# One projection loop for q, k and v, through one ring of four PSUM buffers

### What is the reference?

```python
x = x + 0.5 * ffn(layernorm(x))     # 16 heads, the 4 best by a router; softmax attention
x = x + attn(layernorm(x))          # causal differential attention, 16 half-heads of 64
x = x + 0.5 * ffn(layernorm(x))

def attn(x):
    q = rope(rmsnorm((x @ Wq.T).reshape(B, T, 16, 64)))
    k = rope(rmsnorm((x @ Wk.T).reshape(B, T, 16, 64)))
    v = (x @ Wv.T).reshape(B, T, 8, 128)
    a = softmax(causal(q @ k.T / 8))             # one map for each half-head
    a = a[first halves] - lam * a[second halves]
    return (layernorm(a @ v) * (1 - LAMBDA_INIT)) @ Wproj.T
```

### Which lines change?

The projection is one loop of 48 units: q, k and v of a tile in turn, unit u into buffer u % 4. ScalarE casts v of a tile behind the Ln and Exp of that tile's norm, into one of two row buffers, and SyncE stores it behind q and k of that tile. The weights of k and v are loaded after the feed-forward values, and those of q, as before, after the feed-forward attention. So that the v weights can lie in wselg that early, the feed-forward output weights get a buffer of their own; qk_bf gives way to the second row buffer. In the diff the unchanged lines around the edits are cut.

```diff
...
         self.scr2 = self.scr12[:, D:2 * D]
-        self.qk_bf = sbuf("qk_bf", [128, D], BF16)
+        self.vprod2 = sbuf("vprod2", [128, 1032], BF16)
+        self.wo = sbuf("wo", [128, 2048], BF16)
         self.pt = sbuf("pt", [128, 2048], BF16)
...
         self.wsel = self.wselg[:, 0:6144]
-        self.wo = self.wselg[:, 6144:8192]
         self.zt = self.scr12.bitcast(BF16)
         self.qsel = self.qk_strm[:, 0:4096]
         self.ksel = self.qk_strm[:, 4096:8192]
-        self.ln_slots = (self.qk_bf[:, 0:D], self.pt[:, 0:D], self.pt[:, 1024:2048], self.vprod[:, 0:D])
+        self.v_rows = (self.vprod, self.vprod2)
+        self.ln_slots = (self.vprod2[:, 0:D], self.pt[:, 0:D], self.pt[:, 1024:2048], self.vprod[:, 0:D])
 
...
-        self.d_v = a("d_v")
+        self.d_v = [a(f"d_v{i}") for i in range(2)]
...
 
-    for u in range(2 * NT):
-        n = 32 * b + u
-        if u % 2 == 0:
-            tt = u // 2
+    weights = (k.big_b[:, 0:NC * D], k.big_b[:, NC * D:2 * NC * D], k.wselg)
+    t.wait_ge(k.d_aw[2], 16 * (b + 1))
+    for u in range(3 * NT):
+        tt, w = u // 3, u % 3
+        if w == 0:
             t.wait_ge(k.d_ln[tt % 4], 16 * (4 * (3 * b + 1) + tt // 4 + 1))
         if u >= 4:
-            t.wait_ge(k.ap_sq, n - 3)
-        project(u // 2, k.big_b[:, (u % 2) * NC * D:(u % 2 + 1) * NC * D], k.pwide[u % 4]).then_inc(k.ap, 1)
-    t.wait_ge(k.d_aw[2], 16 * (b + 1))
-    for tt in range(NT):
-        if tt < 4:
-            t.wait_ge(k.ap_sq, 32 * b + 29 + tt)
-        else:
-            t.wait_ge(k.av_ev, 16 * b + tt - 3)
-        project(tt, k.wselg, k.pwide[tt % 4]).then_inc(k.av, 1)
+            before, kind = (u - 4) // 3, (u - 4) % 3
+            if kind == 2:
+                t.wait_ge(k.av_ev, 16 * b + before + 1)
+            else:
+                t.wait_ge(k.ap_sq, 32 * b + 2 * before + kind + 1)
+        project(tt, weights[w], k.pwide[u % 4]).then_inc(k.av if w == 2 else k.ap, 1)
     t.wait_ge(k.av_ev, 16 * (b + 1))
...
             n = 32 * b + 2 * tt + w
-            pw = k.pwide[(2 * tt + w) % 4]
+            pw = k.pwide[(3 * tt + w) % 4]
             if n >= 4:
...
         s.activation(out=k.qkrstd, in_=st[:, 256:288], func=AF.Exp, scale=-0.5)._wait_ge(*c.at).then_inc(*c.on(k.ap_rs))
-    vp = k.vprod[:, 0:1032].rearrange("p (h c) -> p h c", h=NH)[:, :, 0:128]
-    s.wait_ge(k.av_ones, b + 1)
-    for tt in range(NT):
-        n = 16 * b + tt
-        if n:
-            s.wait_ge(k.d_v, 16 * n)
-        s.copy(vp, k.pwide[tt % 4].rearrange("p (h c) -> p h c", h=NH))._wait_ge(k.av, n + 1).then_inc(*c.on(k.av_ev))
+        if tt == 0:
+            s.wait_ge(k.av_ones, 2 * b + 2)
+        if n >= 2:
+            s.wait_ge(k.d_v[tt % 2], 16 * (n // 2))
+        s.copy(k.v_rows[tt % 2].rearrange("p (h c) -> p h c", h=NH)[:, :, 0:128],
+               k.pwide[(3 * tt + 2) % 4].rearrange("p (h c) -> p h c", h=NH))._wait_ge(k.av, n + 1).then_inc(*c.on(k.av_ev))
 
...
                 v.wait_ge(k.d_ln[i], 64 * (3 * b + 2))
-            v.memset(k.vprod[:, 0:1032].rearrange("p (h c) -> p h c", h=NH)[:, :, 128:129], 1.0).then_inc(*c.on(k.av_ones))
+            for vr in k.v_rows:
+                v.memset(vr.rearrange("p (h c) -> p h c", h=NH)[:, :, 128:129], 1.0).then_inc(*c.on(k.av_ones))
         cosb = k.cosb_bf[:, tt * 32:(tt + 1) * 32][:, None, None, :].broadcast_to(wide)
...
     if ci == 0:
+        g.wait_ge(k.fv, 16 * (f + 1))
+        load_square(g, slot[1], w["attn_wkT"], k.d_aw[1])
+        load_square(g, k.wselg, w["attn_wvT"], k.d_aw[2])
         g.wait_ge(k.fa, 16 * (f + 1))
         load_square(g, slot[0], w["attn_wqT"], k.d_aw[0])
-        load_square(g, slot[1], w["attn_wkT"], k.d_aw[1])
-        g.wait_ge(k.fo, 16 * (f + 1))
-        load_square(g, k.wselg, w["attn_wvT"], k.d_aw[2])
 
...
                             k.ap_rope, n + 1).then_inc(k.d_qk[slot], 16)
+        q.dma_start(out=k.vhat_d.rearrange("(t p) c -> t p c", p=128)[tt], in_=k.v_rows[tt % 2])._wait_ge(
+            k.av_ev, 16 * b + tt + 1).then_inc(k.d_v[tt % 2], 16)
     for i in range(4):
...
     pair_transposes(0)
+    for i in range(2):
+        q.wait_ge(k.d_v[i], 128 * (b + 1))
+    pair_values(0)
     pair_transposes(1)
-    for tt in range(NT):
-        q.dma_start(out=k.vhat_d.rearrange("(t p) c -> t p c", p=128)[tt], in_=k.vprod[:, 0:1032])._wait_ge(
-            k.av_ev, 16 * b + tt + 1).then_inc(k.d_v, 16)
-    q.wait_ge(k.d_v, 256 * (b + 1))
-    pair_values(0)
     pair_values(1)
+
     def turn_z(p):
```

### What did one profiled run look like?

The page is one execution under the profiler, slowest core; times in us unless marked ns, Lnnn a source line. Parts: engine busy times, 40 slices in busy tenths (PEclk is TensorE's granted clock), DMA queues, the critical chain, the costliest instruction groups (busy, mean ns, idle before and its releaser), DMA issues.

```text
span 2289.6 us, 49799 instructions; the slowest of 8 cores (2268.1 to 2289.6 us)
## 1 busy us (share of the span) xinstructions
PE 1784.1 (78%) x20784; PEld 1023.1 (45%) x20850; DVE 993.4 (43%) x2760; ACT 1313.8 (57%) x1650; POOL 231.1 (10%) x322
## 2 busy tenths in 40 slices
PE   1887788865888879787878779886768888788778
PEld 0365333323766643365314552332356667335551
DVE  3510369910666654311263115797036666442013
ACT  2269634413999952179431994443279999111990
POOL 0200000000333310200002000000023333001000
PEclk9899879987999999899779996998879999898995
DMA  7500571134144212300493007412333432122003
GB/s 172 92 5 12 80 129 56 56 92 93 33 73 76 48 21 56 56 6 12 133 232 46 9 11 120 105 56 76 87 72 55 76 54 34 38 56 37 11 10 149
DMA packets 296972, 150.77 MB, mean 66 GB/s; under 512 B 260830, under 2 KB 266990, under 8 KB 296754
## 3 DMA queue, kind: packets, MB, share of 16 engines
q1 hardware_dynamic: 276306, 122.15, 23.0%
q0 software_dynamic: 20448, 25.43, 7.8%
HBM read 76.43 MB, written 42.01 MB: 52 GB/s over the span
## 4 chain that ended last, share of the span: by engine, by line
ACT 35%; PE 30%; DVE 19%; DMA 8%; issue 4%; SPq 3%; another core or an unknown queue 2%; POOL 0%; DVEq 0%; ACTq 0%; POOLq 0%
ACT big_b L558 21%; ACT big_b L613 11%; PE ps L483 5%; PE ps L455 5%; DMA vhat_d<-vprod 5%; PE ps L374 4%; PE ps L292 4%; DVE vstrips L787 3%; DVE stats L780 3%; PE ps L432 3%; PE ps L304 2%; PE ps L376 2%; DVE pt L799 2%; PE ps L259 2%; DVE zstrip L852 2%
## 5 line engine op out<-in xcount | busy, mean ns | idle before, releaser
L613 ACT ACTIVATE big_b<-ps 128x1024 bf16<-128x1024 f32 x544 | 504.9, 1064 | 40.4 <-PE ps L432 40.4
L558 ACT ACTIVATE big_b<-ps 128x1024 bf16<-128x1024 f32 x512 | 469.8, 1790 | 9.5 <-PE ps L327 9.5
L455 PE MATMUL ps<-vstrips,big_b 128*128 128x129 bf16 x4352 | 316.5, 222 | 77.6 <-DVE big_b L873 68.8
L455 PEld LDWEIGHTS ps<-vstrips,big_b 128*128 128x128 bf16 x4352 | 254.6, 98 | 121.0 <-issue 93.1
L327 PE MATMUL ps<-qk_strm 64*128 64x128 bf16 x4096 | 204.7, 222 | 129.8 <-ACT big_b L558 123.8
L526 ACT ACTIVATE vstrips<-x_res 128x1024 bf16<-128x1024 f32 x96 | 101.3, 1055 | 312.0 <-DVE x_res L886 140.9
L395 PE MATMUL ps<-big_b,reg_a 128*128 128x512 bf16 x1002 | 238.8, 398 | 38.6 <-ACT scr L579 33.8
L432 PE MATMUL ps<-qk_strm 64*128 64x128 bf16 x4352 | 186.9, 221 | 50.4 <-ACT vprod L592 39.6
L940 POOL TENSOR_TENSOR big_b<-big_b,tri_bf 128x256 bf16<-128x256 bf16 x256 | 172.3, 676 | 416.7 <-ACT big_b L613 416.7
L327 PEld LDWEIGHTS ps<-qk_strm 64*128 64x128 bf16 x4096 | 118.1, 95 | 188.0 <-ACT big_b L558 166.9
L861 DVE RECIPROCAL stats<-ps 128x2 f32<-128x2 f32 x256 | 42.5, 166 | 362.6 <-PE ps L455 362.3
(11 more groups left out here) (131 smaller groups left out, 1883.1 us busy)
## 6 DMA issues: line engine op xcount, KB each, us to landing
x_res<-x SPq DMA_DIRECT2D x32, 512.0 KB, 9.1
y<-x_res SPq DMA_DIRECT2D x32, 512.0 KB, 2.9
vhat_d<-vprod SPq DMA_DIRECT2D x32, 258.0 KB, 2.7
vstrips<-vhat_d SPq DMA_DIRECT2D x16, 516.0 KB, 5.3
qhat_d<-zstrip SPq DMA_DIRECT2D x32, 256.0 KB, 2.0
khat_d<-zstrip SPq DMA_DIRECT2D x32, 256.0 KB, 2.1
big_b<-attn_wqT POOLq DMA_DIRECT2D x2, 2048.0 KB, 16.5
big_b<-attn_wkT POOLq DMA_DIRECT2D x2, 2048.0 KB, 28.7
```

What stands on the lines that cost most here:

```text
L455: i = t.matmul(k.pb[o % 2][:, hi * 129:(hi + 1) * 129], pslot(k, n)[:, c0:c0 + 128], k.vstrips[:, v0:v0 + 129], start=(kt == 0 and hi == 0 ...
L558: s.activation(out=pslot(k, n), in_=k.psc[n % 3], func=AF.Exp, scale=0.125)._wait_ge(k.fs, FFN_GROUPS * f + n + 1).then_inc(*c.on(k.fe))
L613: s.activation(out=pslot(k, n), in_=k.psc[n % 3], func=AF.Exp, scale=0.125)._wait_ge(k.cs, CORE_GROUPS * b + n + 1).then_inc(*c.on(k.ce))
```

### How fast was the old version?

| | |
|---|---|
| measured, median of 3 (lowest to highest) | 2292.17 us (2289.76 to 2293.42) |
| the profiled execution | 2291.13 us, span of its slowest core 2289.6 us |
| spans of the 8 cores | 2268.1 to 2289.6 us |
| busy: PE, DVE, ACT, POOL | 1784.1, 993.4, 1313.8, 231.1 us |
| v casts (ACT, L592), 32 of 1013 ns | busy 32.4 us, idle before them 140.1 us, all for DMA vhat_d<-vprod |
| stores of v (vhat_d<-vprod), 32 of 258 KB | 2.7 us from issue to landing |
| share of the chain that ended last: DMA vhat_d<-vprod, DVE vstrips L787, DVE stats L780 | 5%, 3%, 3% |

### Did it help?

New time over old: 0.9581, so faster.

The kernel after takes 2191.12 us at the median of four executions against 2292.8 us of four, ratio 0.9581 (95% interval 0.9493 to 0.967), about 96 us less by the ratio.

The account below looks back on a forecast made before the run. The prediction took TensorE to bound the projection loop at 11.2 us a tile; 54 us less a batch, 108 us for two, gave 2184 us, with perhaps a few more from fewer loads: 2181 us, between 2150 and 2214.

Parts of the forecast that it names:

- TensorE becomes the limit: Causal projection loop: TensorE instead of VectorE sets the pace, 0.233 us a matmul, 11.2 us a tile against VectorE's 9.16.
- The tail behind the loop: From VectorE's end near 493 us to the core's start at about 505 us: k store, transposing loads, strip of values.
- the last k store: Behind VectorE's end in the causal projection: the store was taken at 2.1 us.
- the strip of values: Load just before the causal core's start, taken at 5.0 us.
- the two transposing loads: Between the k store and the strip of values: taken to end up to 4.8 us later.
- The sum: Projection start to causal core: 54 us less a batch, 108 us for two, giving 2184 us.
- Half clock in the loop: Projection stage: TensorE at half clock, about 22 us a tile, about 2540 us; chance of slower by over 0.2%: 0.02.
- The few microseconds from fewer loads at the stage's start: Start of the causal projection, DMA share 1.05: fewer loads there may give back a few more us.

### Why was the prediction right?

**The main cause.** The v projections moved from behind the loop over q and k into TensorE's gaps inside it, where it had been busy for 119.8 of 143.5 us. From the first matmul of the causal projection to the causal core's first value matmul the kernel before took 251.5 and 247.7 us in its two batches, the kernel after 196.8 and 196.1: 106 us less. With v put behind q and k again, and two row buffers and the early loads kept, it was 231.8 and 230.8 us, so the interleaving, put on top of these two, carries 35.0 and 34.7 us, about two thirds. The 36.6 us left come with the second row buffer and the early loads as long as v stands behind the loop. No run takes these two apart, but 7.2 us of them lie in the loop over q and k, in which no v is cast (157.0 and 156.8 us against 160.8 and 160.2), and the rest in the tail behind it. In the interleaved loop the second buffer brings next to nothing: with one buffer the stretch was 198.0 and 195.9 us.

**TensorE becomes the limit: right, the rate too slow.** The prediction took 0.233 us a matmul, 11.2 us a tile, from TensorE's busy time in a stretch of the kernel before in which it had gaps and a granted clock of 0.95 on average. Without gaps it measured 0.2156 us, 10.35 us a tile, at a granted clock of 1.00, the 2.4 GHz level: 107.60 us busy of 107.60 for 499 weight loads. Most of the difference was clock. In the stretch of the kernel before every third tile, four in all, ran in part at the 1.2 GHz level (two tiles of its slowest core; stretch, length, then PE, PEld, DVE, ACT, POOL busy with counts, PEclk, DMA share, GB/s):

```profile
410.30:419.10 8.80, 8.70 (x31) 3.48 (x32) 8.01 (x13) 3.85 (x6) 0.00 (x0) 0.81 0.16 61
419.40:426.60 7.20, 7.07 (x32) 3.04 (x32) 6.63 (x11) 2.25 (x5) 0.00 (x0) 1.00 0.19 73
```

Four tiles at 8.70 instead of 7.07 us make 6.5 us, of the 8.8 us by which 515 matmuls at 0.233 us exceed 515 at 0.2156. From the first matmul to VectorE's end the prediction had 185.5 us (307.5 to 493); it was 174.5. The Trainium skill, page "TensorE: Matmul & The Clock Gate", section "Wait — 56ns, not 53.3ns?", gives 215.7 ns from start to start of matmuls of 512 columns at 2.4 GHz; by that, as an estimate, 48 take 10.35 us, and the trace agrees (10.35 us a tile).

**The tail behind the loop: right in kind, too short by 10 us.** The prediction had 12 us from VectorE's end to the first value matmul, from what the k store, the transposing loads and the value strip took before. It was 22.6 and 21.9 us. The main mis-sized term is the last k store, 9.58 us instead of 2.07 on the slowest core. There the strip of values was issued at 504.72 us:

```profile
504.72 1.01 SPq L1037 DMA_DIRECT2D vstrips<-vhat_d  x1
```

So the two transposing loads before it, from 498.80 us on, took 5.9 us instead of 4.8, and from the strip's issue to the first value matmul at 512.21 us it was 7.5 instead of 5.3. GpSimd issues the 2 MB load of the output projection's weights as soon as the last v is projected, here at 482.99 us, and it is under way for 20.2 us. Before, that moment lay among the last v stores, and two of them paid for it (8.55 and 5.92 us); the change brings it to the last k store and to the first transposing loads, which are on the path to the core. With that load moved into the core the k store took 2.59 us and the stretch 14.0 and 13.4 us, near the 12 of the prediction. The Trainium skill, page "DMA: Bandwidth & Descriptors", section "Issuing engines are not separate DMA queues", says that transfers issued by different engines run on the same 16 DMA engines and interleave; this trace agrees, with the DMA share at 1.04 behind the loop, where SyncE's store and GpSimd's load are under way together.

**The sum came out because two errors cancel.** The loop was 11 us shorter than predicted and the tail 10 us longer, so 54 us a batch was predicted and 54.7 and 51.6 us came. A right total is no evidence for its terms.

**The rest of the difference.** 108 us were predicted from the stretch and 106 came (medians of the cores), but the span of the slowest core fell by 100.1 us, from 2289.6 to 2189.5. The slowest core of the kernel after reached its first projection 6.4 us later than the slowest core before (314.03 against 307.6 us). The median of the eight spans went from 2278.1 to 2166.8 us, by 111. The cores of one run differ by up to 59 us in the kernel after, and the slowest sets the time. One source is visible in the last output stage, 96 matmuls in each case: TensorE was busy for 47.52 us on the slowest core and 27.41 on the fastest, at granted clocks of 0.51 and 1.00. Why a core is granted one or the other there was not tried.

**Half clock in the loop: did not happen.** The feared case was that TensorE, without gaps, would be granted half its clock. In the first 16 us of the loop it was granted 0.82 to 0.90, and 1.00 in the 151 us behind them, in all eight cores and both batches.

**The few microseconds from fewer loads at the stage's start: not seen in the sum.** With v behind q and k again and the early loads kept, the loop over q and k was 157.0 and 156.8 us, 3.8 and 3.4 less than before. In the interleaved loop TensorE, busy without a gap, sets the pace; what the early loads do there is to keep v's weights off the path: loaded after the feed-forward output stage, they cost 15.9 and 15.1 us.

### What carries over to other kernels?

Where one stage leaves an engine idle and the next one needs only that engine and a serial chain of copies, put the second stage's units into the first's period: a wait of 140.1 us before the casts became 1.1 us with the same single buffer, because the period covers it. Take the new period from the busy engine's rate in a stretch without gaps and with the granted clock that it will have, since an average over gaps and two clock levels was too long here (0.233 us against 0.2156). Then ask what the earlier end sets free: a bulk load tied to it moves along, here from two stores of v onto the store and loads that the next stage waits for, where it costs 8 us a batch.

### What did the runs show of the hardware?

The same 96 matmuls of the feed-forward output stage at the program's end, on two cores of one execution of the kernel after (stretch, length, then PE, PEld, DVE, ACT, POOL busy with counts, PEclk, DMA share, GB/s; first core 3, then core 7):

```profile
2137.50:2185.50 48.00, 47.52 (x96) 7.22 (x96) 18.55 (x16) 0.00 (x0) 0.00 (x0) 0.51 0.41 164
```

```profile
2098.60:2126.20 27.60, 27.41 (x96) 6.54 (x96) 18.40 (x16) 0.00 (x0) 0.00 (x0) 1.00 0.67 269
```

The first is at the 1.2 GHz level (0.51 on average), the second at 2.4 GHz, and 20 us lie between them. TensorE counts as busy throughout in both, so the busy share alone does not show it; the granted clock does. The other surprise was how much a small transfer is stretched by a bulk load from another queue: a k store of 256 KB took 9.58 us beside the 2 MB load and 2.59 without it, and a value strip 14.72 us beside it, in the kernel with v behind q and k again, against 5.03 in the kernel before, where the load was issued 23 us earlier.
